# Low halves of the attention values: VectorE instead of GpSimd

### What is the reference?

```python
O = jnp.einsum('hst,bthe->bshe', A, V).reshape(b, s, dim)
mu = O.mean(axis=-1, keepdims=True)
var = O.var(axis=-1, keepdims=True)
Y = (O - mu) / jnp.sqrt(var + GN_EPS) * gn_gamma + gn_beta
W = jax.nn.relu(x @ wg_w)
return W * Y @ wo_w
...
h = bit_linear(rms_norm(x, gamma), w1)   # rounds activations to 8-bit steps, weights to -1, 0, 1
h = jax.nn.gelu(h, approximate=False)
return bit_linear(h, w2)
```

### Which lines change?

GpSimd's list loses `cut_v`, and VectorE's list gets it, with the same operands, the same wait for `v_hi` and the same semaphore to count up. In VectorE's list it stands behind `group_shift(i + 1, 1)` and ahead of the conversion to bf16.

```diff
--- before.py
+++ after.py
@@ -744,13 +744,6 @@
 
     @block.gpsimd
     def _(pool):
-        def cut_v(q):
-            if q == 0:
-                pool.sem_inc(vlo_done, 1)
-                return
-            pool.wait_ge(vhi_done, q + 1)
-            nc.gpsimd.tensor_tensor(v_lo[:], v, f32(v_hi[:]), ALU.subtract).then_inc(vlo_done, 1)
-
         def group_pow(q, s):
             pool.wait_ge(omom_done, 6 * q + 3 * s + 3)
             nc.gpsimd.tensor_tensor(orstd[:], ove[:], mhalf[:, 0:2], ALU.pow).then_inc(orstd_done, 1)
@@ -768,8 +761,7 @@
             pool.wait_ge(y_done, 4 * q + j + 1)
             nc.gpsimd.tensor_tensor(y[:, j], y[:, j], keep["gam"][:], ALU.mult).then_inc(yg_done, 1)
 
-        for s in (vlo_done, zlo_done):
-            pool.sem_inc(s, START)
+        pool.sem_inc(zlo_done, START)
         nc.gpsimd.memset(mhalf[:], -0.5).then_inc(consts_done, 1)
         nc.gpsimd.memset(rnd[:], ROUND).then_inc(consts_done, 1)
         pool.wait_ge(consts_done, 3)
@@ -777,7 +769,6 @@
             at(times_gain, i, 2)
             at(group_pow, i + 1, 1)
             at(times_gain, i, 3)
-            at(cut_v, i + 2)
             for k in range(4):
                 at(cut_z, i + 1, k)
             at(group_pow, i + 2, 0)
@@ -980,7 +971,14 @@
             nc.vector.scalar_tensor_tensor(out=x2[:, j], in0=ps_y[:], scalar=dq2[:, j:j + 1],
                                            in1=x1(c)[:, j], op0=ALU.mult, op1=ALU.add).then_inc(x2_done, 1)
 
-        for s in (z_done, x1_done, hq_done, x2_done, yq_done):
+        def cut_v(q):
+            if q == 0:
+                dve.sem_inc(vlo_done, 1)
+                return
+            dve.wait_ge(vhi_done, q + 1)
+            nc.vector.tensor_tensor(v_lo[:], v, f32(v_hi[:]), ALU.subtract).then_inc(vlo_done, 1)
+
+        for s in (z_done, x1_done, hq_done, x2_done, yq_done, vlo_done):
             dve.sem_inc(s, START)
 
         nc.vector.tensor_scalar(dq2w[:], keep["wmean"][:, 1:2], keep["gains"][:, 2:3], None, ALU.mult).then_inc(consts_done, 1)
@@ -996,6 +994,7 @@
             at(group_stats, i + 1, 1)
             at(residual, i - 1, 1)
             at(group_shift, i + 1, 1)
+            at(cut_v, i + 2)
             at(to_bf16, i - 1, 3)
             at(pair_scale, i, 1)
             at(scale_h, i, 0)
```

### What does the profiler show before the change?

How to read it: one execution, slowest core, us unless ns; L and a number is a source line. 1 busy time by engine, 2 the same in 40 slices (tenths; PEclk the granted TensorE clock), 3 DMA queues, 4 the chain that set the end, 5 groups by cost and what they waited for, 6 DMA issues and landing times.

```text
span 1995.2 us, 27354 instructions
## 1 busy us (share of the span) xinstructions
PE 1902.0 (95%) x9922; PEld 1545.5 (77%) x9922; DVE 1485.3 (74%) x2246; ACT 994.5 (50%) x1426; POOL 1027.3 (51%) x794
## 2 busy tenths in 40 slices
PE   6999769999998669999999999999999999999999
PEld 5888655666663558888888888888888888888887
DVE  5787559888886887967876886886886787787323
ACT  4447547777765444345336337336444533633432
POOL 1110144444430866655666756666566665675464
PEclk8999889999999879999999999999999999999999
DMA  5866414556666214334234234233332422421422
GB/s 201 311 242 232 176 62 122 153 140 164 151 156 117 81 48 136 90 92 143 75 111 148 79 105 128 86 119 96 114 119 77 143 86 100 148 80 64 137 101 69
DMA packets 170637, 249.72 MB, mean 125 GB/s; under 512 B 91880, under 2 KB 93288, under 8 KB 164232
## 3 DMA queue, kind: packets, MB, share of 16 engines
q1 hardware_dynamic: 170216, 247.88, 40.1%
q10 hardware_dynamic: 288, 0.10, 0.0%
HBM read 193.15 MB, written 33.69 MB: 114 GB/s over the span
## 4 chain that ended last, share of the span: by engine, by line
PE 63%; POOL 3%; issue 1%; DVE 1%; ACT 0%; POOLq 0%; ACTq 0%; DVEq 0%
PE e_ps_out L54 6%; PE e_ps_u L54 6%; PE e_ps_out L56 6%; PE e_ps_out L55 6%; PE e_ps_u L55 6%; PE e_ps_u L56 6%; PE e_ps_g L55 4%; PE e_ps_g L54 4%; PE e_ps_g L56 4%; PE e_ps_m L56 4%; PE e_ps_m L55 4%; PE e_ps_m L54 4%; PE e_ps_m L2903 1%; PE e_ps_m L2975 1%; PE e_ps_m L2964 1%
## 5 line engine op out<-in xcount | busy, mean ns | idle before, releaser
L1437 POOL TENSOR_TENSOR e_gu_lo<-e_gu_raw,e_gu_hi 128x1024 fp32r<-128x1024 f32 (+1 forms) x128 | 278.3, 2178 | 179.5 <-ACT e_gu_hi L1758 179.1
L2332 DVE TENSOR_REDUCE e_x3T<-e_zp 128x128 f32<-128x1024 f32 x123 | 256.0, 2081 | 1.2
L1442 POOL TENSOR_TENSOR e_dn_lo<-e_dn_raw,e_dn_hi 128x512 fp32r<-128x512 f32 x128 | 180.1, 1408 | 99.7 <-ACT e_dn_hi L1764 98.8
L1449 POOL TENSOR_TENSOR gate_held<-e_sg,e_wb 128x512 f32<-128x512 f32 x96 | 137.3, 1431 | 129.1 <-ACT e_sg L1772 85.8
L54 PE MATMUL e_ps_u<-e_xn_hi,e_gu_hi 128*128 128x512 f32 x512 | 201.7, 394 | 0.9 <-ACT gate_held L1778 0.9
L54 PE MATMUL e_ps_out<-e_dn_hi,e_hd_hi 128*128 128x512 f32 x512 | 201.7, 394 | 0.0
L55 PE MATMUL e_ps_u<-e_xn_lo,e_gu_hi 128*128 128x512 f32 x512 | 199.7, 390 | 0.0
L56 PE MATMUL e_ps_out<-e_dn_hi,e_hd_lo 128*128 128x512 f32 x512 | 199.5, 390 | 0.0
L56 PE MATMUL e_ps_u<-e_xn_hi,e_gu_lo 128*128 128x512 f32 x512 | 199.5, 390 | 0.0
L55 PE MATMUL e_ps_out<-e_dn_lo,e_hd_hi 128*128 128x512 f32 x512 | 199.5, 390 | 0.0
L2246 DVE TENSOR_TENSOR e_hd_lo<-gate_held,e_hd_hi 128x512 fp32r<-128x512 f32 x128 | 148.7, 1162 | 65.6 <-ACT e_hd_hi L1788 65.3
(11 more groups left out here) (339 smaller groups left out, 4996.8 us busy)
## 6 DMA issues: line engine op xcount, KB each, us to landing
e_gu_raw<-in_mgu SPq DMA_DIRECT2D x96, 512.0 KB, 3.8
e_dn_raw<-in_md SPq DMA_DIRECT2D x128, 256.0 KB, 2.8
e_wb<-wts SPq DMA_DIRECT2D x8, 1536.0 KB, 7.6
c<-in_ctxT SPq DMA_DIRECT2D x8, 1024.0 KB, 6.5
raw_w<-in_w1T SPq DMA_DIRECT2D x8, 1024.0 KB, 4.9
x_held<-in_w2T SPq DMA_DIRECT2D x8, 1024.0 KB, 7.4
gates<-gate_held SPq DMA_DIRECT2D x8, 1024.0 KB, 4.9
vals<-o SPq DMA_DIRECT2D x8, 1024.0 KB, 5.1
```

The lines of the kernel that those rows point to most:

```text
L1437: nc.gpsimd.tensor_tensor(gu_lo[:, s % 2, a], gu_raw[:, s % 2, a], f32(gu_hi[:, s % 2, a]), ALU.subtract).then_inc(gulo_done, 1)
L1442: nc.gpsimd.tensor_tensor(dn_lo[:, s % 2], dn_raw[:, s % 2], f32(dn_hi[:, s % 2]), ALU.subtract).then_inc(dnlo_done, 1)
L1449: nc.gpsimd.tensor_tensor(sgw[:], sg[:], wb[:, (s - SHARED) // 2], ALU.mult).then_inc(sgw_done, 1)
L2332: nc.vector.tensor_reduce(x3T[:, lb, hh * P:(hh + 1) * P].rearrange("p (b n) -> p b n", b=B), zv(5, (1, 8), (21, 8)), AX.X, ALU.add).then_ ...
```

### How fast was the old version?

| what | value |
|---|---|
| profiled execution | 1996.98 us, span 1995.2 us |
| TensorE / VectorE / ScalarE / GpSimd busy over the span | 95% / 74% / 50% / 51% |
| 250 to 300 us: TensorE / VectorE busy, granted clock | 34.15 / 30.20 us of 50, 0.81 |
| 300 to 350 us: the same | 47.93 / 45.08 us of 50, 1.00 |
| 400 to 450 us: the same | 50.00 / 44.23 us of 50, 1.00 |
| making `v_lo` (L752, GpSimd) | 7 times, 257.3 to 521.9 us, 4.49 to 5.58 us each |
| round at 423 us: `v_hi` made by ScalarE | 425.40 to 427.31 us |
| the same round: last conversion to bf16 (L974, VectorE) | starts 429.69 us, lasts 1.22 us |
| transposing DMA of what it wrote, issue to landing | median 4.4 us |
| the matmuls that read the transposed part (L1078) | start 439.85 us |

### Did it help?

The kernel needs nearly the same time, 0.22% less.

The kernel after takes 1992.7 us (median of 10 runs, 1991.19 to 1994.12) against 1996.89 us before (10 runs, 1995.24 to 1999.19). The ratio is 0.9978 with a 95% interval of 0.9969 to 0.9988, so about 4.2 us by the medians, and 2.4 to 6.2 us by the interval. The profiled executions took 1992.61 us (span 1990.8 us) and 1996.98 us (span 1995.2 us).

The account below looks back on a forecast made before the run. TensorE bounds the middle rounds, but at their start waits for a chain through the held shift; 1997.5 - 4.1 = 1993.4 us, less a few tenths of idling, gives 1993.1 us, range 1990.6 to 1996.2 us.

Parts of the forecast that it names:

- the case that the forecast called most likely: Whole kernel: faster by over 0.2%, chance 0.56, against 0.37 for within 0.2% and 0.07 for slower by over 0.2%.
- 4.1 us off the path: Start of the rounds: without the held shift, ScalarE's `o` starts at about 257.74 in place of 261.86 us.
- a few tenths more behind it: After the start: shorter idling takes the time from 1993.4 to 1993.1 us, as TensorE carries the shift to the end.
- Forecast 2.3 us from another pass over 128x2048: The cut on VectorE: an estimated 2.3 us, until about 259.9 us, fitting into idle time before gating.
- The way to slower: Middle rounds: a 5.6 us cut on VectorE makes the conversion's data some 1.1 us late in 5 rounds, 1998.9 us.
- a wash: Middle rounds: VectorE loses a stall of 3.1 us and gains 2.3 us of work.
- the 2.2 us for the DMA: Middle round: converted data land at about 437.6 us, their matmuls start at 439.85 us, so 2.2 us of slack remain.

### Why was the prediction right?

**The cause.** The change makes the kernel 4.2 us faster (1996.89 to 1992.7 us; 2.4 to 6.2 us by the interval) because, once, at the start of the attention rounds, a 128x2 operation of VectorE no longer waits for a 4.49 us operation of GpSimd. The group norm's shift lasted 4.44 us there and lasts 0.16 us now; ScalarE's normalization starts 4.48 us after the shift's start before, and 0.19 us after. The chain from there over TensorE's transposes was what TensorE waited for (8.61 us before, 4.32 us after). Moving only the first of the seven cuts gives 0.9983 of the time before, moving the other six gives 0.9999. The ratio of the whole change, 0.9978, is just past the bound of the case that the forecast called most likely (faster by over 0.2%), and its interval (0.9969 to 0.9988) lies on both sides of that line.

**The holding.** The forecast read the 4.44 us as VectorE held while GpSimd's large operation ran. Three runs bear that out. With the cut left on GpSimd but behind the shift, the gain is there (1993.02 us). With half the cut on GpSimd, the shift lasts 2.29 us beside GpSimd's 2.34 us. With the shift written as two 128x1 operations with one tensor input each, it is not held, though GpSimd cuts alongside (1993.55 us); so the form of VectorE's operation decides. The Trainium skill, page "SBUF — State Buffer", section "Who interferes with whom", says that VectorE and GpSimd share one pair of memory ports, which is an exclusive lock: a VectorE instruction with two inputs from SBUF, or in a mode with two ports, contends for it with a GpSimd instruction that reads SBUF, and `tensor_reduce` never does. The traces here agree: the two-input shift and the 128x2 `astep` were held (4.44 and 3.25 us), while a 128x1024 reduction in the middle of GpSimd's cut took its usual 1.21 us. In which mode `astep` ran no trace shows.

**The size.** Forecast 4.1 us off the path and a few tenths more behind it. Measured in the trace, `o` starts 4.37 us earlier, 0.08 us of which it had when the shift began, so the path got 4.29 us shorter. The forecast was short by 0.2 us because it put 0.2 us between the end of the shift and `o`; in the row that it read, `o` starts 0.20 us after the shift's start (247.57 to 247.77 us) and 0.04 us after its end. Read so, that row gives 4.28 us. Behind it nothing was added: 16 matmuls that follow a wait of 4.8 us for a DMA took 5.63 us in place of 5.31 us, and in the middle rounds the lead is 4.2 us. The expectation of extra tenths was not borne out, and is too small for the runs to show. That the whole forecast gain of 4.4 us came so near is partly luck: the tenths that did not come stood in for those that were misread.

**The cut's own price on VectorE.** Forecast 2.3 us from another pass over 128x2048; all seven take 2.28 us. The way to slower, a cut of 5.6 us, did not come about. At the start it lies in time in which VectorE would have waited for ScalarE: the gating follows 1.37 us after it.

**The middle rounds.** Forecast as a wash, because TensorE is busy there all the time. That held: with the six later cuts moved, `astep` falls from 3.25 to 0.17 us and the time stays (0.9999, 0.9990 to 1.0008). But the room was looked for in the wrong place. The forecast followed the conversion to bf16 and its transposing DMA and found 2.2 us; the narrow place is the chain from VectorE's quantization step over ScalarE to TensorE's transposes. Before the change the `az` that frees their bank ended near 437.8 us and they started at 438.98 us, some 1.2 us of room; after it, there are some 2.0 us. The change widened the tight place by 0.9 us, because `astep` is no longer held. With the cut made three times in the middle rounds (4.6 us more), TensorE waits 2.54 to 2.64 us there in each of six rounds and, from 350 to 550 us, never for that DMA, and the kernel takes 2014.9 us. This does not refute the 2.2 us for the DMA, since the matmuls that read its data came some 2.5 us later too; it shows that the other chain is the tighter one.

**The place behind the shift.** With the cut one place earlier on VectorE, ScalarE's normalization comes 1.63 us later and the kernel measures 1994.7 us (0.9988); the intervals overlap, so this part is shown by the trace and only suggested by the times.

What stays open: the runs show which operations were held, and for how long, but not each condition of the form apart. The 128x1 version differs from the shift in width and in how its second factor is read, and which of the two frees it was not tried.

### What carries over to other kernels?

Look for tiny VectorE operations with the duration of a GpSimd operation that runs beside them; their end gives them away, and an average over the line hides them (this line had a median of 0.22 us and a maximum of 4.44 us). Then ask of each whether an engine that sets the end waits for it: here one such stall cost about 4.2 us, and six later stalls of some 3.1 us, one per round, cost nothing that the runs could see. It can be cured by moving GpSimd's work, by one wait that puts it behind the small operation, or by a form of the small operation that is not held; all three gave the same time here within their uncertainty.

### What did the runs show of the hardware?

The holding works both ways: GpSimd's cut took 4.49 us at the start, and 5.58 us in the middle round, where a VectorE conversion of 1.22 us had started 0.02 us ahead of it. Where GpSimd's cut had to wait for the shift, it began 0.22 us behind such a conversion and took 5.38 us. Both times it ended 4.38 us after the conversion's end, nearly as if it had begun there.

In the kernel with three passes, TensorE was idle for 2.54 to 2.64 us in each of six rounds. Behind three of these waits the granted clock was 0.50 for about 3 us, and a wait of 2.54 us cost up to 4.54 us, as 24 matmuls behind it took 6.66 us in place of 4.66 us. Behind the other three the granted clock stayed at 1.00, and the matmuls cost at most 0.28 us more. What decides between the two, the runs do not show.
